# An adder convolution's chunk of 256 quads written out: no inner loop, no staged weights, and the next chunk's convolution one matmul at a time

**Trace summary.** One profiled execution on the slowest core, in us unless ns is written; L12 is line 12 of the kernel. 1 busy time (PEld: TensorE's weight loads), 2 busy tenths in 40 slices (PEclk: granted clock), 3 DMA queues, 4 the chain that ended last, 5 costly groups with the idle time before them and its releaser, 6 DMA issues. The chain is left out here.

```text
span 24620.8 us, 534882 instructions
## 1 busy us (share of the span) xinstructions
PE 23263.6 (94%) x239444; PEld 9571.9 (39%) x239444; DVE 22405.4 (91%) x14754; ACT 21480.3 (87%) x9419; POOL 8696.0 (35%) x1719
## 2 busy tenths in 40 slices
PE   9999999999999999998999999999999999999888
PEld 3333333333333333333333333333333333333466
DVE  8999999999999999998999999999999999999766
ACT  7989999898999989997999999999999999999533
POOL 3333333433333343353333334333333334355100
PEclk9999999999999999999999999999999999999999
DMA  0000000000000000000000000000000000000100
GB/s 9 2 7 2 4 4 2 7 2 7 2 4 4 2 7 1 4 2 11 2 2 7 2 7 2 4 4 2 7 2 7 2 4 4 2 4 2 18 25 24
DMA packets 264951, 130.05 MB, mean 5 GB/s; under 512 B 246504, under 2 KB 247792, under 8 KB 260720
## 3 DMA queue, kind: packets, MB, share of 16 engines
q1 hardware_dynamic: 262768, 95.01, 2.7%
HBM read 54.56 MB, written 38.54 MB: 4 GB/s over the span
## 5 line engine op out<-in xcount | busy, mean ns | idle before, releaser
L488 ACT ACTIVATE l_act_ring<-l_y,l_w_now 128x3024 f32<-128x3024 f32 (+2 forms) x7680 | 20772.7, 2792 | 1792.2 <-PE l_psum L600 1787.8
L600 PE MATMUL l_psum<-l_dve_ring,l_pick 128*32 128x448 f32 (+2 forms) x121856 | 20809.2, 523 | 467.4 <-DVE l_dve_ring L415 463.6
L600 PE MATMUL l_psum<-l_act_ring,l_pick 128*32 128x448 f32 (+2 forms) x107520 | 20792.8, 525 | 242.5 <-DVE l_dve_ring L415 242.5
L405 DVE TENSOR_SCALAR l_dve_ring<-l_y,l_w_now 128x3024 f32<-128x3024 f32 (+2 forms) x8704 | 14953.9, 1772 | 1595.5 <-PE l_psum L600 1495.9
L350 POOL COPY l_w_now<-l_wadd 128x36 f32 (+1 forms) x512 | 7045.7, 13761 | 14116.0 <-PE l_psum L600 14115.2
L600 PEld LDWEIGHTS l_psum<-l_act_ring,l_pick 128*32 128x32 f32 x107520 | 6840.0, 110 | 7307.3 <-issue 6081.9
L600 PEld LDWEIGHTS l_psum<-l_dve_ring,l_pick 128*32 128x32 f32 x121856 | 6940.8, 110 | 6095.3 <-issue 4870.0
L415 DVE SCALAR_TENSOR_TENSOR l_dve_ring<-l_y,l_w_now,l_dve_ring 128x2916 f32<-128x2916 f32 x2048 | 6653.5, 3249 | 0.0
L353 POOL COPY l_pick<-l_strip 128x32 f32 (+1 forms) x1024 | 1543.8, 1535 | 0.0
L559 PE MATMUL l_psum<-l_xin,l_wq 128*128 (+2 forms) x2016 | 824.4, 567 | 283.1 <-issue 156.6
L559 PEld LDWEIGHTS l_psum<-l_xin,l_wq 128*128 128x128 f32 x2016 | 399.5, 202 | 714.5 <-issue 714.3
(11 more groups left out here) (146 smaller groups left out, 3141.6 us busy)
## 6 DMA issues: line engine op xcount, KB each, us to landing
l_xin<-x SPq DMA_DIRECT2D x32, 392.0 KB, 7.5
kept<-l_xin SPq DMA_DIRECT2D x8, 1568.0 KB, 5.1
l_xin<-kept SPq DMA_DIRECT2D x8, 1568.0 KB, 6.6
kept<-l_xin SPq DMA_DIRECT2D x32, 392.0 KB, 19.0
t_conv_in<-kept SPq DMA_DIRECT2D x32, 392.0 KB, 3.4
t_x_in<-x SPq DMA_DIRECT2D x32, 392.0 KB, 3.9
out<-t_out_ch SPq DMA_DIRECT2D x32, 392.0 KB, 2.4
l_act_ring<-w_shift SPq DMA_DIRECT2D x2, 576.0 KB, 3.7
```

The costliest lines, as they stand in the source:

```text
L405: made = dve.tensor_scalar(tile, window(y[parity], tap), w, None, ALU.max)
L488: act.activation(tile_of(act_ring, ACT_SLOT[t], tap), window(y[parity], tap), ACT.Abs, bias=w_now[:, p, g, tap:tap + 1], scale=-1.0).then_ ...
L600: last = pe.matmul(bank_out(g, tap, b), pick[:, p, 0 if maker == "a" else 1, :], bank_in(tile, tap, b), start=False, stop=False, skip_grou ...
```

**Timings so far.**

| what | before |
|---|---|
| median of 3 | 24596.36 us (24592.78 to 24604.76) |
| profiled execution, its own time | 24622.52 us |
| its span | 24620.8 us |
| granted TensorE clock, mean | 0.984 |
| TensorE matmuls busy | 23263.6 us (94%) |
| VectorE busy | 22405.4 us (91%) |
| ScalarE busy | 21480.3 us (87%) |
| GpSimd busy | 8696.0 us (35%) |
| tiles of ScalarE, L488 | 7680, mean 2792 ns |
| maxima of VectorE, L405 | 8704, mean 1772 ns |
| merges of VectorE, L415 | 2048, mean 3249 ns |
| TensorE idle before L600 for the merge L415 | 702.3 us, 650 times |
| VectorE idle before L405 for TensorE | 1491.7 us, 836 times |

**Computes.**

```python
def adder_conv(x, w):
    patches = lax.conv_general_dilated_patches(x, filter_shape=(3, 3), window_strides=(1, 1), padding=[(1, 1), (1, 1)])
    ...
    def per_channel(wc):
        return -jnp.sum(jnp.abs(p - wc[None, :, None]), axis=1)
...
out = adder_conv(shift_conv(x, w_shift1, stride=1), w_add1)
out = jax.nn.relu(batchnorm(out, bn1_gamma, bn1_beta))
out = adder_conv(shift_conv(out, w_shift2, stride=1), w_add2)
out = batchnorm(out, bn2_gamma, bn2_beta)
return jax.nn.relu(out + residual)
```

**Modification.** The step of four channels and its inner loop are gone: the plan now has all 32 channels of a group, 256 quads for each chunk, written out in the code, so weights and patterns are read in place and GpSimd stages nothing. The two rings of tiles are planned over the whole chunk. `CHANNEL` and `MERGED` are new: other taps and makers in the quads, with two merged tiles in the first quad; the tiles of one quad that are merged are first all begun and then all merged. A piece of the next `y` is one matmul at a time, between quads given by `TAP_AT`, every 32 quads from the 20th on, and its eviction, its sum and the normalisation stand at fixed quads. At a turn the banks are evicted one by one, each when the last quad's matmuls of that bank are done (`bank_done`).

```diff
@@ -24,8 +24,6 @@
 
 GROUPS = 4
 PER_GROUP = C // GROUPS
-JS = 4
-STEPS = PER_GROUP // JS
 ACT_SLOTS, DVE_SLOTS = 5, 6
 ACT_AHEAD, DVE_AHEAD = 3, 4
 
@@ -33,25 +31,31 @@
 NW, N, NE, WEST, MID, EAST, SW, S, SE = range(TAPS)
 
 
-MERGED = ((N, NW), (WEST, SW), (EAST, NE), (S, SE))
+MERGED = ((N, NW), (WEST, NW), (EAST, NE), (N, NE))
 
 
 
 
 CHANNEL = (
-    ((N, N, N, N), "mvaa"),
-    ((MID, MID, MID, MID), "avav"),
+    ((N, N, N, N), "maam"),
+    ((MID, MID, MID, MID), "avva"),
     ((WEST, WEST, WEST, WEST), "amva"),
-    ((SW, SE, SW, SW), "vaav"),
+    ((NE, NE, NW, NW), "vava"),
     ((EAST, EAST, EAST, EAST), "vama"),
-    ((SE, NE, SE, NE), "vava"),
-    ((S, S, S, S), "aavm"),
-    ((NE, NW, NW, NW), "avvv"),
+    ((SW, SW, SW, SW), "avav"),
+    ((S, S, S, S), "vavv"),
+    ((SE, SE, SE, SE), "avav"),
 )
 BY_MAX = tuple(tuple(sorted([taps[g] for taps, makers in CHANNEL if makers[g] != "a"] + [MERGED[g][1]]))
                for g in range(GROUPS))
-PIECE_AT, SUM_AT = 20, 45
-SUM_QUAD = 16
+
+
+
+HEAD = len(CHANNEL)
+FIRST_PIECE, PIECE_EVERY = 20, 32
+TAP_AT = tuple(5 * n // 2 for n in range(TAPS))
+KEEP_AT, SUM_AT, KEEP_SUM_AT = 24, 26, 29
+NORM_AT = 14
 SUM_ROW = 32
 
 
@@ -68,34 +72,32 @@
 def plan():
 
     quads, act, dve = [], [], []
-    first, last = [], []
-    for p in range(JS):
-        first.append(len(quads))
+    for j in range(PER_GROUP):
         for taps, makers in CHANNEL:
             q, quad = len(quads), []
             for g, (tap, maker) in enumerate(zip(taps, makers)):
                 tiles = act if maker == "a" else dve
                 corner = MERGED[g][1] if maker == "m" else None
                 assert maker != "m" or tap == MERGED[g][0]
-                quad.append((len(tiles), maker, p, tap))
-                tiles.append((q, p, g, tap, corner))
+                quad.append((len(tiles), maker, j, tap))
+                tiles.append((q, j, g, tap, corner))
             quads.append(quad)
-        last.append(len(quads) - 1)
...
+    return quads, act, dve
+
+
+QUAD_PLAN, ACT_PLAN, DVE_PLAN = plan()
 QUADS = len(QUAD_PLAN)
 ACT_TILES, DVE_TILES = len(ACT_PLAN), len(DVE_PLAN)
 DVE_BASES = sum(corner is not None for _, _, _, _, corner in DVE_PLAN)
 
 
-def first_of(tiles, p):
-
-    return min(n for n, tile in enumerate(tiles) if tile[1] == p)
+def piece_of(q, at):
+
+    k, rest = divmod(q - FIRST_PIECE - at, PIECE_EVERY)
+    return k if rest == 0 and 0 <= k < BANKS else None
 
...
+        def pick(j, by_max):
+
+            return strip[:, by_max, PER_GROUP - 1 - j:2 * PER_GROUP - 1 - j]
+
+        def w_of(g, j, tap):
+            return wadd[:, g, j, tap:tap + 1]
...
-            def body(c, parity, jj, results_out=None):
-                u = c * STEPS + jj
-                bases = 0
-                for q in range(QUADS):
-                    merged = None
+            def tiles(c, parity, first, last, results_out=None):
+                for q in range(first, last):
                     mine = [t for t in range(DVE_TILES) if DVE_PLAN[t][0] == q]
+                    merged = []
                     for t in sorted(mine, key=lambda t: DVE_PLAN[t][4] is None):
-                        _, p, g, tap, corner = DVE_PLAN[t]
+                        _, j, g, tap, corner = DVE_PLAN[t]
                         if t == DVE_AHEAD and results_out:
                             results_out()
-                        if t == first_of(DVE_PLAN, p):
-                            dve.wait_ge(staged, u * (3 * JS) + 3 * (p + 1))
                         tile = tile_of(dve_ring, DVE_SLOT[t], tap)
-                        w = w_now[:, p, g, tap:tap + 1]
-                        dve.wait_ge(quads_done, u * QUADS + QUADS + freed_by(DVE_BEFORE[t], DVE_PLAN))
-                        made = dve.tensor_scalar(tile, window(y[parity], tap), w, None, ALU.max)
+                        dve.wait_ge(quads_done, c * QUADS + QUADS + freed_by(DVE_BEFORE[t], DVE_PLAN))
+                        made = dve.tensor_scalar(tile, window(y[parity], tap), w_of(g, j, tap), None, ALU.max)
                         if corner is None:
                             made.then_inc(dve_tiles, 1)
                         else:
                             made.then_inc(dve_base, 1)
-                            bases += 1
-                            merged = within(tile, tap, corner), p, g, corner
-                    if merged:
-                        part, p, g, corner = merged
-                        dve.wait_ge(dve_base, u * DVE_BASES + bases)
-                        dve.scalar_tensor_tensor(part, window(y[parity], corner), w_now[:, p, g, corner:corner + 1], part,
+                            bases = sum(n <= t and DVE_PLAN[n][4] is not None for n in range(DVE_TILES))
+                            merged.append((bases, within(tile, tap, corner), g, j, corner))
+                    for bases, part, g, j, corner in merged:
+                        dve.wait_ge(dve_base, c * DVE_BASES + bases)
+                        dve.scalar_tensor_tensor(part, window(y[parity], corner), w_of(g, j, corner), part,
                                                  ALU.max, ALU.add).then_inc(dve_tiles, 1)
 
             def results(c):
-                dve.wait_ge(quads_done, (c + 1) * STEPS * QUADS + QUADS)
                 dve.wait_ge(stored, 16 * store.dmas * (c + 1))
                 for b in range(1, BANKS, 2):
+                    dve.wait_ge(bank_done, c * (BANKS - 1) + b + 1)
                     dve.tensor_copy(out_now[:, b * BANK_PIX:(b + 1) * BANK_PIX], dist[:, b, :]).then_inc(dve_kept, 1)
 
...
-            def keep_piece(c, parity, jj):
-                act.wait_ge(piece_done, (c + 1) * BANKS + jj)
-                act.activation(y[1 - parity][:, bass.ds((jj - 1) * BANK_ROWS, BANK_ROWS), :], rows_of(piece_ps), ACT.Copy)\
+            def keep_piece(c, parity, k):
+                act.wait_ge(piece_done, (c + 1) * BANKS + k + 1)
+                act.activation(y[1 - parity][:, k * BANK_ROWS:(k + 1) * BANK_ROWS, :], rows_of(piece_ps), ACT.Copy)\
                     .then_inc(piece_kept, 1)
 
-            def keep_sum(c, jj):
-                act.wait_ge(sum_done, (c + 1) * BANKS + jj)
-                act.activation(planes[SUM_ROW:SUM_ROW + 1, bass.ds((jj - 1) * BANK_PIX, BANK_PIX)], sum_ps[0:1, :], ACT.Copy)\
+            def keep_sum(c, k):
+                act.wait_ge(sum_done, (c + 1) * BANKS + k + 1)
+                act.activation(planes[SUM_ROW:SUM_ROW + 1, k * BANK_PIX:(k + 1) * BANK_PIX], sum_ps[0:1, :], ACT.Copy)\
                     .then_inc(sum_kept, 1)
 
-            def body(c, parity, more, jj, results_out=None):
-                u = c * STEPS + jj
-                for t, (q, p, g, tap, _) in enumerate(ACT_PLAN):
-                    if t == PIECE_AT and more:
-                        keep_piece(c, parity, jj)
-                    if t == SUM_AT and more:
-                        keep_sum(c, jj)
-                    if t == ACT_AHEAD and results_out:
-                        results_out()
-                    if t == first_of(ACT_PLAN, p):
-                        act.wait_ge(staged, u * (3 * JS) + 3 * (p + 1))
-                    act.wait_ge(quads_done, u * QUADS + QUADS + freed_by(ACT_BEFORE[t], ACT_PLAN))
-
-                    act.activation(tile_of(act_ring, ACT_SLOT[t], tap), window(y[parity], tap), ACT.Abs,
-                                   bias=w_now[:, p, g, tap:tap + 1], scale=-1.0).then_inc(act_tiles, 1)
+            def tiles(c, parity, more, first, last, results_out=None):
+                for q in range(first, last):
+                    if more:
+                        if q == NORM_AT:
+                            normalise(c + 1)
+                        if piece_of(q, KEEP_AT) is not None:
+                            keep_piece(c, parity, piece_of(q, KEEP_AT))
+                        if piece_of(q, KEEP_SUM_AT) is not None:
+                            keep_sum(c, piece_of(q, KEEP_SUM_AT))
+                    for t in range(ACT_TILES):
+                        if ACT_PLAN[t][0] != q:
+                            continue
+                        _, j, g, tap, _ = ACT_PLAN[t]
+                        if t == ACT_AHEAD and results_out:
+                            results_out()
+                        act.wait_ge(quads_done, c * QUADS + QUADS + freed_by(ACT_BEFORE[t], ACT_PLAN))
+                        act.activation(tile_of(act_ring, ACT_SLOT[t], tap), window(y[parity], tap), ACT.Abs,
+                                       bias=w_of(g, j, tap), scale=-1.0).then_inc(act_tiles, 1)
 
             def results(c):
-                act.wait_ge(quads_done, (c + 1) * STEPS * QUADS + QUADS)
                 act.wait_ge(stored, 16 * store.dmas * (c + 1))
                 act.wait_ge(counted, BANKS * (c + 1))
                 for b in range(0, BANKS, 2):
+                    if b < BANKS - 1:
+                        act.wait_ge(bank_done, c * (BANKS - 1) + b + 1)
+                    else:
```

(105 more changed lines are left out.)

**Predicted.** TensorE and VectorE were taken as nearly level, their work order deciding. Steps with a piece gain 3.0 us 98 times, others 3.8 us 30 times: 408 less 14 x 3.4, so 360 us more, about 24,950 us, range 24,720 to 25,080.

**After the run.** Slower: a run takes 5.9% more time than it did.

The changed kernel takes 26056.07 us (median of 4, 26043.35 to 26056.65) against 24600.56 us before (4 runs): a ratio of 1.059, 95% interval 1.0572 to 1.0609. It is slower by 1,456 us, where 360 were forecast.

What follows compares the result with a forecast made beforehand.

Steps and rivals of the forecast that it cites:

- the mechanism: Behind quad 6 of a channel, VectorE owes 8.1 us plus 0.2 hand-over while TensorE has only quad 7, 4.9 us.
- the direction: The whole kernel was expected to get slower, with chance 0.81.
- GpSimd's copies: Beside VectorE's channels: removing the copies frees no VectorE time, 41.3 us standing with 5.7 or 41.3 us of them.
- the hole: TensorE before each channel's first quad: 3.4 us idle, so a channel goes from 40.0 to 43.4 us.
- the rival: VectorE runs ahead through the tile order, TensorE binds at 167.5 us a step, about 23,750 us; faster had chance 0.13.
- the sum: Whole kernel: 408 us over all steps less 14 x 3.4 at the turns, 360 us more.
- The clock: TensorE behind each channel's idle time: no cost for a lower clock was included.
- A convolution tap: TensorE between quads: 0.75 us per matmul, eight counted in a step because two of ten fall in the idle time.
- A turn: At the 14 turns the eviction hides the 3.4 us of idle time, taking 14 x 3.4 us off.

**Why the kernel became slower, and what the prediction missed.**

The main cause is the new plan of the quads, which puts two merged tiles of VectorE into a channel's first quad ("maam"): VectorE begins both before it merges either, TensorE waits for the second merge in every channel, and then works at half clock for a while. The new plan alone, in the old loop, took 26081.18 us against 24601.26; the changed kernel with the old plan took 23946.56.

Right: the mechanism and the direction. It was forecast that the second tile's slot is freed by quad 6 of the channel before, that VectorE then owes 8.1 us against quad 7's 4.9, and that TensorE stands for 3.4 us a channel. It stands for 3.35 us (2.43 with a tap inside), behind 8.05 us of VectorE; its wait for merges grew from 702 us to 1,524. Right, too, that GpSimd's copies cost VectorE nothing, and that the hole can't be filled by VectorE running ahead; that was the rival by which the time would have been 23,750 (its own steps, 9.1 us less in 98 of them and 9.8 in 30, give about 23,410).

Wrong: the sum, 360 us instead of 1,456. It failed in three terms.

- The hole was priced by its idle time alone. The clock was put at nothing, without a reason. Behind the hole TensorE works at half clock, 1.2 instead of 2.4 GHz, mostly for 3.4 us: 2,027 us in the adder layers against 515, and 1,749 against 372 with a matmul running, which costs 689 us. With matmuls of zero weights put into the hole the half-clock time fell to 396 us and the kernel by 728 us, though the first quad of 296 channels still waited for the same merge. This is nearly two thirds of the miss of 1,096 us. The Trainium skill, in "TensorE: Matmul & The Clock Gate", section "Terms", prices time at the lower clock as that time times the share of the pulses left out, here a half. The traces agree roughly: by that rule the 1,631 us that the zero weights took away are 816, against 728 measured; by the part in which a matmul was running it is 736.
- A convolution tap (one matmul of the next chunk's convolution) between two quads was priced at 0.75 us, two passes of a burst. It takes 1.05: in the rows below the next quad's first pass starts 1.42 us behind the last pass of the quad before, 0.37 of which is that pass. Eight such matmuls (seven taps and a sum; two taps fall in the hole) in 98 steps at 0.3 us more are 235 us.
- A turn was to hide the hole, 48 us less. VectorE's evictions stand behind both merges in its order, so the banks' reopening waited longer for them instead (110 us against 58; with its other waits 131 against 87, so 44 us more where 48 less were forecast). The three terms make 1,016 of the 1,096 us; the rest wasn't attributed.

These rows are TensorE's of the changed kernel, around one tap (start, length):

```profile
5009.36 0.54 PE L582 MATMUL l_psum<-l_dve_ring,l_strip 128*32 128x448 f32 x1
5009.83 1.02 PE L559 MATMUL l_psum<-l_xin,l_wq 128*128 128x448 f32 x2
5010.78 0.56 PE L582 MATMUL l_psum<-l_act_ring,l_strip 128*32 128x448 f32 x1
```

Summed from the two traces, the adder layers grew by 1,449 us. TensorE is idle 814 us more before quads and 44 more at the turns, and 283 less before the convolution's matmuls, which had stood in one burst of nine a step and waited 157 us for nothing that the profile shows, the rest for the input and for ScalarE. Its busy time grew by 876 us: 689 are the clock, and the other 187 are the dearer taps against the columns that the new plan saves, which weren't measured apart.

The other parts of the change do gain where no such hole comes back: with the old plan the kernel took 655 us less than before. In that trace TensorE is idle 517 us less before quads (193 us against 710) and 283 less before the convolution's matmuls, while its busy time is 142 us longer, as the taps cost more than in a burst and the clock gives back only 40. So evening the rings and taking the burst out of the loop both go with it; which part of the 517 us comes from the ring, which from the spread taps and which from the loop was not tried. With the new plan the same parts gain only 25 us (26081.18 against 26056.07): idle time falls by 299 us, 285 of it before the convolution, busy time grows by 275, and a hole that comes back in every channel leaves nothing to even out.

Order within the quad is the smallest repair: merging the first tile before the second is begun took 24351.23 us, 1,705 us less than the change as it was made, by one order on one engine. The old plan of the quads did better still, at 23946.56 us.

**What to carry to other kernels.**

When two engines that feed each other through a ring are nearly level, price a new order by its worst point: which slot gates each tile, what the producer owes from that moment, and what the consumer has left to do. Where TensorE is the engine that waits, add to each hole the half-speed stretch behind it, and look at the granted clock microsecond by microsecond, since a mean of 0.956 against 0.984 looks harmless and was 689 us. Don't leave long operations bunched: spread them over the quads, or finish one before beginning the next.

**What the runs showed of the hardware.**

Holes shorter than this kernel's full one cost the clock too. In the adder layers of the changed kernel's trace 121 of 168 idle times of TensorE of 2.0 to 2.5 us were followed within 2 us by a stretch at half clock, and 219 of 286 of 3.2 to 3.6 us; in the kernel before, 9 of 325 of 1 to 2 us. So the same hole may or may not cost: at 5004.62 us a hole of 3.35 us was followed by full speed, at 5241.23 one of 2.43 us by half. Matmuls with zero weights and live data, of 16 columns for each of the four groups, were enough to keep the clock here: none of the 286 idle times of 1 to 2 us in the kernel with them was followed by half clock.

A matmul of the full 128 columns put between two quads costs more than in a burst: 1.05 us in the rows around one tap, against 6.87 us for a burst of nine in the kernel before, or 0.76 each.
